# Second layer's values of a two-layer graph network spread by pairs of tiles instead of all at once

## The diff under test

`V1` is indexed by the tile itself. The transfers of tiles 0 and 1 are issued when these two are copied, those of tiles 2 and 3 when these are copied: four transfers each, eight in all as before, of the same size. For one transfer to cover both tiles of a pair, odd tiles have to stand in `v_tok` with the two heads of each pair of heads exchanged; ScalarE does this with two instructions of 192 columns instead of one of 384. So `values1_made` counts six for an iteration instead of four, and `last_reader` counts accordingly. `attend1(pair)` waits for its own pair's transfers. The matrix products are the same in number, size and order.

```diff
-        V1 = sb("V1", [P, 2, 2, 2, PAIRS1, E1])
+        V1 = sb("V1", [P, 2, TILES, PAIRS1, E1])
...
-        values1_spread = sem("values1_spread")
+        values1_spread = [sem("values1_spread_0"), sem("values1_spread_1")]
...
+        values1_jobs = [("values1_made", 1, values1_made, VALUES1, k) for k in range(TILES)]     # VALUES1 = 6
...
                 if real(it - layer):
-                    return signal, (it - layer) * n + (k + 1)
+                    done = k + 1 + (k + 1) // 2 if name == "values1_made" else k + 1
+                    return signal, (it - layer) * n + done
...
                 if real(j):
-                    sp.wait_ge(values1_made, TILES * (j + 1))
-                    if real(j - 1):
-                        sp.wait_ge(attn1_full, 2 * j)
-                    for g in range(2):
-                        for r in range(2):
-                            for b in range(2):
-                                sp.dma_start(V1[64 * r:64 * r + 64, g, b].rearrange("p q k e -> p (q k) e"),
-                                             v_tok[64 * g:64 * g + 64, 2 * b:2 * b + 2]
-                                             .rearrange("p q (k o e) -> p (q k) o e", o=2, e=E1)[:, :, r ^ b])\
-                                    .then_inc(values1_spread, 16)
+                    for pair in range(2):
+                        sp.wait_ge(values1_made, VALUES1 * j + 3 * (pair + 1))
+                        if pair == 0 and real(j - 1):
+                            sp.wait_ge(attn1_full, 2 * j)
+                        for g in range(2):
+                            for r in range(2):
+                                sp.dma_start(V1[64 * r:64 * r + 64, g, 2 * pair:2 * pair + 2].rearrange("p t k e -> p (t k) e"),
+                                             v_tok[64 * g:64 * g + 64, 2 * pair:2 * pair + 2]
+                                             .rearrange("p t (k o e) -> p (t k) o e", o=2, e=E1)[:, :, r])\
+                                    .then_inc(values1_spread[pair], 16)
...
-                        act.activation(v_tok[:, 2 * (t % 2) + t // 2], ps[:, job("values1_made", t) % BANKS, 0:D], ACT.Copy)\
-                            .then_inc(values1_made, 1)
+                        bank = ps[:, job("values1_made", t) % BANKS, 0:D]
+                        if t % 2 == 0:
+                            act.activation(v_tok[:, t], bank, ACT.Copy).then_inc(values1_made, 1)
+                        else:
+                            for o in range(2):
+                                act.activation(v_tok[:, t].rearrange("p (k o e) -> p k o e", o=2, e=E1)[:, :, 1 - o],
+                                               bank.rearrange("p (k o e) -> p k o e", o=2, e=E1)[:, :, o], ACT.Copy)\
+                                    .then_inc(values1_made, 1)
...
-                    pe.wait_ge(values1_spread, 128 * (j + 1))
+                    pe.wait_ge(values1_spread[pair], 64 * (j + 1))
...
-                                                   V1[rows, g, b, pair, k], KT[rows, q, at * P + g * N:at * P + (g + 1) * N],
+                                                   V1[rows, g, t, k], KT[rows, q, at * P + g * N:at * P + (g + 1) * N],
```

More of the change, by code:

```diff
@@ L27 @@
 SLOPE = 0.2
+VALUES1 = 6
 P1_TILE, P1_PAIR = D + N, 2 * (D + N)
@@ L255, in two_layer_gnn @@
             + jobs("k_copied", 1, k_copied, 3)
-            + jobs("values1_made", 1, values1_made, 4)[0:2]
+            + values1_jobs[0:2]
             + jobs("scores1_shifted", 1, scores1_shifted, 4)
-            + jobs("values1_made", 1, values1_made, 4)[2:4]
+            + values1_jobs[2:4]
             + jobs("probs0T_copied", 0, probs0T_copied, 6)
@@ L286, in last_reader @@
                     return None
-                _, layer, signal, n, k = RING[at]
+                name, layer, signal, n, k = RING[at]
                 if real(it - layer):
-                    return signal, (it - layer) * n + (k + 1)
+                    done = k + 1 + (k + 1) // 2 if name == "values1_made" else k + 1
+                    return signal, (it - layer) * n + done
         def bias_by_act(i):
@@ L1000, in values0 @@
                     if real(g - 2) and t == 0:
-                        dve.wait_ge(values1_spread, 128 * (g - 1))
+                        dve.wait_ge(values1_spread[0], 64 * (g - 1))
+                        dve.wait_ge(values1_spread[1], 64 * (g - 1))
                     dve.tensor_tensor(v_tok[:, t].rearrange("p (h e) -> p h e", e=E0),
```

## The program it belongs to

```python
def layer0(f, adj, W, b, w_src, w_dst, H_w, H_b):          # 12 heads of 32
    h = einsum('bnd,ade->bane', f, W)
    th = tanh(h)
    attn = th @ w_src + swapaxes(th @ w_dst, 2, 3)
    attn = where(adj, where(attn >= 0, attn, 0.2 * attn), -999.0)
    out = elu(heads_joined(softmax(attn) @ h + b))
    gate = sigmoid(f @ H_w.T + H_b)
    return gate * out + (1 - gate) * f

def layer1(f, Wq, bq, Wk, bk, Wv, bv, Wf, bf, adj):        # 6 heads of 64
    q, k, v = heads(f @ Wq + bq), heads(f @ Wk + bk), heads(f @ Wv + bv)
    probs = softmax(q @ k.T / 8 + where(adj, 0, -9e15))
    return heads_joined(probs @ v) @ Wf + bf

x = x + layer0(relu(layernorm(x)), adj, ...)
x = x + layer1(relu(layernorm(x)), ..., adj)
```

## Where the time went without the edit

| | before |
|---|---|
| time, median of 3 | 1004.13 us (1003.59 to 1009.23) |
| profiled execution | 1002.51 us |
| its span | 1000.7 us |
| TensorE matmul busy | 917.0 us, 92% |
| VectorE busy | 793.4 us, 79% |
| ScalarE busy | 607.0 us, 61% |
| GpSimd busy | 208.5 us, 21% |
| mean granted TensorE clock | 0.978 of full speed |

### Profiler output for the unedited kernel

One profiled execution on the slowest core, in us unless ns is written; L12 is line 12 of the kernel. 1 busy time (PEld: TensorE's weight loads), 2 busy tenths in 40 slices (PEclk: granted clock), 3 DMA queues, 4 the chain that ended last, 5 costly groups with the idle time before them and its releaser, 6 DMA issues.

```text
span 1000.7 us, 24670 instructions
## 1 busy us (share of the span) xinstructions
PE 917.0 (92%) x9851; PEld 817.2 (82%) x9851; DVE 793.4 (79%) x1537; ACT 607.0 (61%) x1245; POOL 208.5 (21%) x273
## 2 busy tenths in 40 slices
PE   6599999999999899999989999999999999899685
PEld 5287888988788898878889888888978888797675
DVE  5878788888888888788888888878888887888814
ACT  5547568484856748375575748557474765846332
POOL 2204050220505022050401305040040504003020
PEclk9799999999999999999999999999999999999888
DMA  8303252241525224152521415252042525212202
GB/s 221 67 3 33 33 98 34 68 43 20 97 34 97 34 68 43 21 97 33 98 33 48 55 29 97 34 97 33 34 65 34 97 33 93 37 40 26 33 33 64
DMA packets 185077, 56.41 MB, mean 56 GB/s; under 512 B 166402, under 2 KB 184964, under 8 KB 184964
## 3 DMA queue, kind: packets, MB, share of 16 engines
q1 hardware_dynamic: 184964, 54.83, 31.5%
HBM read 17.07 MB, written 12.58 MB: 30 GB/s over the span
## 4 chain that ended last, share of the span: by engine, by line
issue 46%; PE 28%; POOL 12%; SPq 4%; ACT 4%; DVE 3%; DMA 2%; POOLq 0%; ACTq 0%; DVEq 0%
POOL x_in L427 5%; PE ps L685 5%; PE ps L687 5%; PE ps L686 4%; POOL x_in L433 3%; PE ps L752 3%; SPq L366 3%; ACT p L455 3%; PE ps L756 3%; PE ps L753 3%; POOL rstd L405 2%; PE ps L671 2%; DMA V<-v_tok 2%; PE ps L765 1%; PE ps L888 1%
## 5 line engine op out<-in xcount | busy, mean ns | idle before, releaser
L400 POOL TENSOR_SCALAR ve<-mv 128x4 f32<-128x4 f32 x32 | 7.5, 233 | 685.0 <-DVE mv L934 683.8
L944 DVE TENSOR_TENSOR hT1l<-ps,hT1h 128x384 fp32r<-128x384 f32 x128 | 62.9, 551 | 60.0 <-ACT hT1h L460 59.2
L427 POOL TENSOR_TENSOR x_in<-x_in,bf_row 128x384 f32<-128x384 f32 x64 | 85.5, 1368 | 42.8 <-ACT p L455 42.8
L1081 DVE COPY_PREDICATED_SCALAR z<-not_adj,masked 128x768 f32 x64 | 69.9, 1092 | 26.8 <-ACT z L546 26.8
L460 ACT ACTIVATE hT1h<-ps 128x384 fp32r<-128x384 f32 x128 | 52.6, 488 | 43.4 <-PE ps L888 43.2
L509 ACT ACTIVATE ps<-hb_all 128x384 f32<-128x384 f32 x56 | 27.8, 496 | 72.6 <-DVE x_in L1093 72.6
L929 DVE BATCH_NORM_STATS2 stats<-x_in 128x6 f32<-128x384 f32 x128 | 64.7, 546 | 6.1 <-DMA x_in<-in_x_dram 6.0
L527 ACT ACTIVATE QT<-ps,bq_col 128x512 f32<-128x512 f32 x48 | 33.0, 689 | 60.1 <-PE ps L756 60.1
L685 PE MATMUL ps<-Wf_hi,hT1h 128*128 128x384 f32 x192 | 66.5, 346 | 0.4 <-DVE hT1l L944 0.4
L685 PE MATMUL ps<-W_hi,hT0h 128*128 128x384 f32 x192 | 64.8, 337 | 2.0 <-DVE hT0l L944 2.0
L685 PE MATMUL ps<-Wv_hi,hT1h 128*128 128x384 f32 x192 | 66.5, 346 | 0.0
(11 more groups left out here) (132 smaller groups left out, 2688.1 us busy)
## 6 DMA issues: line engine op xcount, KB each, us to landing
x_in<-in_x_dram SPq DMA_DIRECT2D x16, 768.0 KB, 5.1
V<-v_tok SPq DMA_DIRECT2D x64, 192.0 KB, 5.8
V<-v_tok SPq DMA_DIRECT2D x128, 96.0 KB, 2.4
out_dram<-x_in SPq DMA_DIRECT2D x16, 768.0 KB, 3.5
x<-in_L_gnn_H_w_dram SPq DMA_DIRECT2D x1, 576.0 KB, 6.0
QT<-in_L_gnn_W_dram SPq DMA_DIRECT2D x3, 192.0 KB, 6.8
thT<-in_L_gnn_Wq_dram SPq DMA_DIRECT2D x1, 576.0 KB, 5.4
z<-in_L_gnn_Wk_dram SPq DMA_DIRECT2D x1, 576.0 KB, 6.5
```

The costliest lines, as they stand in the source:

```text
L427: pool.tensor_tensor(x_in[:, j % 3, t], x_in[:, j % 3, t], bf_row[:], ALU.add).then_inc(x2_biased, 1)
L944: return dve.tensor_tensor(to[:, :, toks], ps[:, job(name, t) % BANKS, 0:D].rearrange("p (c m) -> p c m", m=P), high[:, :, toks].bitcast(F ...
L1081: dve.copy_predicated(zu, not_adj[:, tiles].unsqueeze(2).broadcast_to((P, 2, PAIRS0, N)), masked0[:].unsqueeze(2).unsqueeze(3).broadcast_t ...
```

## On the chip

Faster: a run takes 4.1% less time than it did.

| | before | after |
|---|---|---|
| median | 1005.73 us (1003.59 to 1009.23, 4 runs) | 964.15 us (963.43 to 967.81, 4 runs) |
| profiled execution | 1002.51 us | 964.57 us |
| its span | 1000.7 us | 962.7 us |
| TensorE matmul busy | 917.0 us, 92% | 915.3 us, 95% |
| ScalarE busy | 607.0 us | 608.3 us |

The ratio of the times is 0.9591, with a 95% interval of 0.9551 to 0.9630. The change takes 4.1% off. In the profiled executions it is 38.0 us of span.

A forecast was written before the change was run, and what follows sets the result against it. The prediction took TensorE to bound the kernel; starting attention 2.25 us earlier, delay from split copies included, in 16 iterations gave 36 us, so 1004 - 36 = 968 us, 8 times in 10 between 963 and 982 us.

The forecast's parts named there:

- The bound: Whole kernel: TensorE, busy 92% of the span, sets the time; its one wait recurring every iteration lies where the change acts.
- the wait for the spread values: TensorE idle for V ahead of the second layer's attention: 37.1 us in 16 waits, 2.3 us each.
- The landing of the last four: Last four transfers, issued alone: 2.7 us drop out, data usable at about 520.9, attention products could run from 520.8.
- What moves along: ScalarE and VectorE, waiting for the attention, move forward with it; nothing else in the loop is tied to an unmoved time.
- The way to the other side: At the attention: wait exchanged for turned probabilities or later VectorE wait, copies add 10 us, 1014 us; slower by over 1%: 0.02.
- the cost of the split copy: ScalarE's odd tiles in two instructions: 0.3 to 0.45 us more each, 0.2 to 0.3 us of it on TensorE's path.
- the path that the prediction named: Tile 3's added copy time delays the exponentials behind it and, through the division, the turned probabilities: 0.2 to 0.3 us.
- the price of a small instruction: ScalarE's split copy: small instructions have nearly the length of large ones, 0.46 against 0.49 us.
- The prediction's 36 us: Whole gain: attention starts at about 521.05 instead of 523.31, 2.25 us earlier in each of 16 iterations.

## Looking back

### Why the prediction was right, and which of its terms were off

**The bound.** The prediction took TensorE for the bound and the wait for the spread values, 37.1 us in 16 waits, for the only large one that came back in every iteration. That was right. After the change TensorE's idle time in the profiled span is 36.3 us shorter, its matmuls were busy 1.7 us less, and the span is 38.0 us shorter (1000.7 to 962.7). The median fell from 1005.73 to 964.15 us, 41.6 us. The profiled execution of the kernel before, 1002.51 us at a mean granted clock of 0.978, was faster than all of 17 further ones, the fastest of which took 1002.56 us at 0.978 and the slowest 1010.95 us at 0.971. The changed kernel stood at 0.980 to 0.985 in its four, and with the wait brought back (all eight transfers issued after the last copy, one wait for both pairs of tiles) the clock was at 0.971 to 0.976 in ten. In the profiled execution before the change the clock fell from its full level (2.4 GHz) to half (1.2 GHz) for 3.4 us just behind four of the 16 waits, and the attention products there took 2.10 to 2.24 us instead of 1.80; after the change it stayed at the full level from 60 to 905 us. So part of what the medians gained is probably granted clock that the waits had cost; how much, no run separates. Over the last 58 us of the profiled run the changed kernel's clock averaged 0.81, against 0.88 over the last 71 us before, so what it had gained in the middle was partly lost there, and its matmuls were busy only 1.7 us less.

**The main cause** is how many transfers stand behind the last copy. SyncE issues one about every 0.67 us, so before the change the issue of the last of eight ended 5.34 us after that of the first began, and TensorE could go on 8.46 us after the first issue. The change sends four of them off while TensorE computes scores and the last two tiles' values. Only four are left when the last tile is copied. Three variants show that this is the cause. With all eight transfers issued after the last copy, and one wait for both pairs of tiles, the kernel took 1009.03 us, 1.0019 times the kernel before. With four issued early, and one wait for all eight, it took 967.66 us (0.9605 times, against 0.9591 for the whole change). With all eight issued after the last copy, and a wait for each pair, it took 989.85 us (0.9821 times): in the iteration looked at, the first pair's products started without a wait 5.81 us after the first issue, and the second pair's waited 1.54 us; over the run TensorE waited 22.1 us there instead of 37.1 us.

| time as a ratio to the kernel before | one wait for both pairs | a wait for each pair |
|---|---|---|
| all eight issued after the last copy | 1.0019 (0.9997 to 1.0041) | 0.9821 (0.9787 to 0.9856) |
| four issued after the first two copies | 0.9605 (0.9577 to 0.9633) | 0.9591 (0.9551 to 0.9630) |

The features don't add up. Separate waits are worth 2% alone and nothing measurable beside the early issue, since then hardly any data are late.

**The landing of the last four** the prediction put too late. It took 4 x 0.67 = 2.7 us off the time at which the eight were usable, which left about 6 us from the end of the last copy, and had TensorE arrive just then. In the iteration looked at, the last transfer's issue starts at about 500.27 - 0.63 = 499.64, and by the median of 2.4 us to landing its data are there at 502.0: 4.4 us behind the end of the last copy (497.63) and 1.4 us before the attention starts (503.46). The DMA engines, 94% busy until 501.6, were 4% busy from 501.9 on. The margin isn't there every time: single transfers took up to 4.0 us to land, and with four issued early and one wait for all eight TensorE waited 0.32 us in one iteration of 16. The step missed on the safe side, and so it did no harm.

"DMA: Bandwidth & Descriptors" of the Trainium skill, in "Rules for kernel authors", advises to issue a transfer early, compute, and wait for its semaphore late; the 4% here is that rule at work. Its section "Issuing engines are not separate DMA queues" calls the time on the sequencer to initiate a transfer usually small relative to the transfer itself. Here it isn't small: 0.67 us for each against 2.4 us from issue to landing, and 5.34 us for eight in a row. But the issue pace isn't shown to be the limit. SyncE was held 0.59 us by the first transfer into its idle queue, so most of that pace is there without others in flight; yet the DMA engines too were 93% busy at 146 GB/s while the eight were under way, and at that rate 96 KB take 0.67 us as well. In six of the 16 iterations of the kernel before, one transfer held SyncE for 1.4 to 1.7 us and issuing the eight took 6.1 to 6.4 us instead of 5.3 to 5.6; TensorE went on 7.9 to 8.2 us after the first issue, no later than in the others (8.1 to 8.9 us, the last iteration aside). So the end of issuing alone doesn't set the time, and a faster issue may bring nothing; no run separates the two.

**What moves along.** The prediction expected ScalarE and VectorE to move forward with the attention and nothing in the loop to hold it back. The rows agree: VectorE's idle time ahead of the attention's low parts fell from 60.0 to 23.2 us, ScalarE's until the attention products from 43.2 to 6.0 us, and of TensorE's waits none grew by more than 1.1 us but for a new 1.4 us in three times, inside the attention products. The way to the other side that the prediction named, a wait on the turned probabilities or a VectorE wait in place of the old one, doesn't appear.

**The term that was too large** is the cost of the split copy. The prediction put 0.3 to 0.45 us on each odd tile and 0.2 to 0.3 us of it on TensorE's path in each iteration, 3 to 5 us in the sum. The pair of instructions lasts 0.55 us against 0.49 for one, 0.06 us more, and with odd tiles copied by one instruction (and the heads left unexchanged) the kernel took 966.72 us, 0.9587 times the kernel before: no faster than with two (0.9591), and eleven of its iterations took 618.55 us against 617.14 us. Nor, in the iteration looked at, did a delay reach TensorE by the path that the prediction named: TensorE turned the probabilities (from 501.15) as soon as the products ahead of them had ended (499.60 + 1.62 = 501.22, to the overlap of the two), without waiting for the exponentials or the division. The prediction had taken the price of a small instruction from one with 128 columns at 0.46 us. That one has a scale and a bias read from SBUF; the plain copy of 192 columns took 0.326 us, less than that for more columns. It had also let the second start only when the first had ended, or little before, while they overlap by about 0.1 us. "ScalarE: Activation LUTs" of the Trainium skill, in "What ACT_TABLE_LOAD costs", gives about 93 ns for each operand that is a pointer to one value a partition, 0.833 ns a column, and an overlap of about 93 ns for neighbours. The durations here, 326 ns for 192 columns and 491 ns for 384, agree with the slope: 165 ns for 192 columns are 0.86 ns each.

**Luck in the sum.** The prediction's 36 us meet the 36.3 us by which TensorE's idle time fell more closely than its terms do. It worked from one iteration whose wait was 2.53 us, while the 16 waits averaged 2.32 us, and the split copy that it charged on TensorE's path took about that excess off again: 16 x 2.25 = 36 us. Without that charge its own figures give 16 x 2.4 = 38.6 us, more than the whole wait of 37.1 us. The other 1.7 us of the 38.0 us are shorter matmuls, which it had not counted.

### What to carry to other kernels

Where an engine waits for a batch of transfers, count how many are issued after the last data they need, times what each adds in a row (here about 0.67 us, by the queue's pace and by the DMA engines' rate alike), and move out all those whose data are ready sooner: a layout that lets half of them go early was worth the whole wait here, at a cost of 0.06 us a copy. Read when data land from the transfers' own times, not from when the waiting engine goes on less the issues saved: here the first gave a margin of 1.4 us and the second none. Take apart which feature pays before adding more: with the early issue in place the separate semaphores gave nothing measurable. Price an instruction from one with the same kinds of operands, not only of the same size.

### What the runs showed of the hardware

Transfers in a row can cost more than one transfer's latency: eight of 96 KB between two SBUF tiles were issued in 5.34 us, while each landed 2.4 us (median) after its issue. They kept the DMA engines 93% busy at 146 GB/s, so the queue's pace and the engines' rate lie together here. The granted clock fell to half (0.52 over the one shown) for 3.4 us behind four of 16 waits of 1.9 to 2.7 us; with the waits gone it stayed full from 60 to 905 us. ScalarE's plain copy of 192 columns from PSUM took 326 ns and two of them in a row 0.54 to 0.55 us, against 491 ns for one of 384, so cutting an instruction in two was nearly free.
